# Score stores of a first attention pass moved from GpSimd's queue into SyncE's order of loads

## The chip, the cores and the metric

One Trainium2 chip runs the kernel on all of its 8 cores. Each core computes one element of the batch of 8 (4096 tokens of 1024 features), with the same program, and no core waits for another. The metric is device time in microseconds (us) of the slowest core; lower is better.

## The reference, cut to what matters

The reference is two layers. Only the attention of the first one is touched:

```
xn = layernorm(x)                      # x: (8, 4096, 1024)
f = xn @ W + b
e = einsum('bsd,btd->bst', f, f) + clip(|t - s|, 0, 10) * 0.01
out = einsum('bst,btd->bsd', softmax(e), f)
x = x + out + binarized_ffn(xn)
...                                    # layer 1: rotating cumulative attention and a tree-gated ffn
```

Since queries and keys are the same f, the matrix of scores e is symmetric before its bias, and the bias is symmetric too.

## The kernel before, in words

The whole work is one program for each engine, written out by hand, with semaphores between them; no scheduler orders anything. `stage_attn` is the attention of layer 0. It has two passes.

**First pass.** The 4096 tokens are 8 chunks (q = 0 to 7) of 512. For each chunk TensorE (`pe_prog`) first makes the projection f from the transposed normalized rows `xT` (L642, 8 units of 8 matmuls, each unit into one of four PSUM banks; ScalarE copies each to `fC`, L840), then the scores of the upper triangle: blocks (a, q) with a = 0 to q of 512 x 512, in four row groups of 128 (L657, one bank each). ScalarE (`copy_e`, L747) copies each group into `est`, a ring of four halves of 128 x 1024 float32; half n takes two groups. GpSimd adds the band of the bias where a half touches the diagonal (L495) and stores the half to DRAM, `e_dram` (L500, 72 stores of 512 KB), then issues loads of w1 with a cast to bf16 (L507), one for every third half. VectorE takes the maxima of each half (`maxima`). A half of the ring is free again when its store has landed (`st_e`) and its maxima are taken; `copy_e` waits for both.

Beside that the next chunk is prepared: SyncE (`sync_prog`) loads four tiles of x rows (L418), VectorE computes their statistics (`stats`, L887 and L888) while it works on the scores of the chunk two before, ScalarE takes the square roots (`root`, L734) between its first copies of the next projection, VectorE normalizes (`normalize`), TensorE transposes (`turn_x`, L563) and VectorE copies the result into `xT` (`keep_x`, L911). `xT` is a single buffer of one chunk. SyncE also stores it to DRAM (`xn_out`, L420, 1 MB), and the first `keep_x` of a chunk waits until the store of the chunk before has landed (`st_xT`).

**Second pass.** Strip s (of 8) needs all 8 blocks of its rows, 1 MB each, which SyncE loads back from `e_dram` into a ring of three buffers `ein` (L433), in the order `FILL[s]`; a load waits until both halves of the block are stored and until the buffer is free. Buffers 0 to 2 lie on the space of `fC` of chunks 0 to 2, so the first three loads wait for TensorE's last use of it (`pe_e`), the others for the exponentials of three loads before (`act_x`). The exponentials of strip 0 (`weigh`, L804) run on ScalarE during the scores of chunk 7, TensorE turns them (`turn_a`, L610) between its score groups, and the products with f follow (L693).

In `sync_prog` of before the order is: for each q the four tiles of chunk q + 1, then the store of `xT` of chunk q; after the last chunk all 64 loads of score blocks:

```
for q in range(NCH):
    if q + 1 < NCH:
        for s in range(4):
            i = 4 * (q + 1) + s
            sync.wait_ge(dve_n, i - 3)
            sync.dma_start(out=xt[:, s * D:(s + 1) * D], in_=x_dram[i * 128:(i + 1) * 128, :]).then_inc(ld_x[s], 16)
    sync.wait_ge(dve_tx, 4 * (q + 1))
    sync.dma_start(out=xn_out[:, :, q * 512:(q + 1) * 512], ...)
```

Of the kernel before, what the change touches and what calls it, by code (L numbers as in the profile page):

```python
# [18 lines left out]
D = 1024  # L19
# [3 lines left out]
NCH = 8  # L23
# [124 lines left out]
def _sb(a, b):  # L148

    return b * (b + 1) // 2 + a  # L150


def _fill_order(s):


    turned = [(t, True) for t in range(s + 1, NCH)]
    plain = [(t, False) for t in [s] + list(range(s))]
    out = []
    while turned or plain:
        if len(turned) >= len(plain):  # L160
            out.append(turned.pop(0))
        else:
            out.append(plain.pop(0))
    return out


FILL = [_fill_order(s) for s in range(NCH)]
# [102 lines left out]
def stage_attn(ctx, x_dram, xn_dram, e_dram, x1p_dram, s1_dram):  # L270
# [6 lines left out]
    def at(name, cols, dtype, off):  # L277
        return nc.alloc_sbuf_tensor_at("at_" + name, [128, cols], dtype, offset=base + off)
# [4 lines left out]
    xt = at("xt", 4 * D, F32, 144 * K)  # L283
    xn = at("xn", 2 * D, BF16, 160 * K)
    xT = at("xT", NKT * 512, BF16, 164 * K)
    est = at("est", 4 * 1024, F32, 172 * K)
# [33 lines left out]
    ein = [at("ein%d" % b, 2048, F32, (64 + 8 * b) * K) for b in range(3)]  # L320
# [4 lines left out]
    def sem(name):  # L325
        return es.enter_context(nc.semaphore("at_" + name))
# [12 lines left out]
    def use_e(e, q):  # L339
        return 8 * (q + 1) + e  # L340
# [3 lines left out]
    ld_x = [sem("ld_x%d" % b) for b in range(4)]  # L344
    st_xT = sem("st_xT")
    st_e = [sem("st_e%d" % b) for b in range(4)]
    ld_e = [sem("ld_e%d" % b) for b in range(3)]
    st_o = [sem("st_o%d" % b) for b in range(3)]
    pe_tx, pe_f, pe_tf, pe_e, pe_ct = sem("pe_tx"), sem("pe_f"), sem("pe_tf"), sem("pe_e"), sem("pe_ct")
    pe_mr, pe_t, pe_z, pe_c = sem("pe_mr"), sem("pe_t"), sem("pe_z"), sem("pe_c")  # L350
    act_sq, act_fe, act_tf = sem("act_sq"), sem("act_fe"), sem("act_tf")
    act_mr, act_x = sem("act_mr"), sem("act_x")
    dve_st, dve_ag, dve_rs, dve_n, dve_tx = sem("dve_st"), sem("dve_ag"), sem("dve_rs"), sem("dve_n"), sem("dve_tx")
# [3 lines left out]
    gp_0, gp_band, gp_z, gp_zp = sem("gp_0"), sem("gp_band"), sem("gp_z"), sem("gp_zp")  # L357
# [24 lines left out]
    def bands(a, b, r):  # L382

        lo = (4 * a + r) * 128 - 9 - 512 * b
        c0, c1 = max(lo, 128 * r if a == b else 0), min(lo + 146, 512)
        return (c0, c1 - c0, c0 - lo) if c1 > c0 else None

    def n_band(a, b, half):

        n = 0  # L390
        for q in range(b + 1):
            for p in range(q + 1):
                for h in range(2):
                    if (q, p, h) > (b, a, half):
                        continue
                    n += any(bands(p, q, r) for r in (2 * h, 2 * h + 1))
        return n

    def sync_prog(sync):
        d = ctx.t  # L400
        sync.dma_start(out=ident[:], in_=d["d_ident"]).then_inc(ld_id, 16)
        for i in range(4):
            sync.dma_start(out=xt[:, i * D:(i + 1) * D], in_=x_dram[i * 128:(i + 1) * 128, :]).then_inc(ld_x[i], 16)
        sync.dma_start(out=bcol[:], in_=d["d_b_col"]).then_inc(ld_c, 16)
        sync.dma_start(out=band[:], in_=d["d_band"]).then_inc(ld_c, 16)
        sync.dma_start(out=identf[:], in_=d["d_identf"]).then_inc(ld_c, 16)
        sync.dma_start(out=freq[:], in_=d["d_fr_col"]).then_inc(fg_const, 16)
        sync.dma_start(out=halfpi[:], in_=d["d_halfpi"]).then_inc(fg_const, 16)
        sync.dma_start(out=fg["binc"][:], in_=d["d_bin_col"]).then_inc(fg_const, 16)
        sync.dma_start(out=fg["paths"][:], in_=d["d_paths"]).then_inc(fg_const, 16)  # L410
        sync.dma_start(out=fg["need"][:], in_=d["d_need"]).then_inc(fg_const, 16)
        xn_out = xn_dram.rearrange("p (k t) -> p k t", k=NKT)
        for q in range(NCH):
            if q + 1 < NCH:
                for s in range(4):
                    i = 4 * (q + 1) + s
                    sync.wait_ge(dve_n, i - 3)
                    sync.dma_start(out=xt[:, s * D:(s + 1) * D], in_=x_dram[i * 128:(i + 1) * 128, :]).then_inc(ld_x[s], 16)  # L418
            sync.wait_ge(dve_tx, 4 * (q + 1))
            sync.dma_start(out=xn_out[:, :, q * 512:(q + 1) * 512],  # L420
                           in_=xT[:].rearrange("p (k t) -> p k t", k=NKT)).then_inc(st_xT, 16)
        for s in range(NCH):
            for pos, (t, turned) in enumerate(FILL[s]):
                g = 8 * s + pos
                a, b = min(s, t), max(s, t)
                for h in range(2):
                    n = 2 * _sb(a, b) + h
                    sync.wait_ge(st_e[n % 4], 16 * (n // 4 + 1))
                if g < 3:
                    sync.wait_ge(pe_e, 4 * _sb(g, 7) + 4)  # L430
                else:
                    sync.wait_ge(act_x, g - 2)
                sync.dma_start(out=ein[g % 3][:], in_=e_dram[_sb(a, b)]).then_inc(ld_e[g % 3], 16)  # L433
        sync.wait_ge(act_x, 8 * NCH)
        sync.dma_start(out=iota[:], in_=d["d_iota512_row"][0:1, :].partition_broadcast(128)).then_inc(fg_iota, 16)
    bl.sync(sync_prog)

    def pool_prog(gpsimd):
# [48 lines left out]
        for q in range(NCH):  # L487
            for a in range(q + 1):
                for h in range(2):
                    n = 2 * _sb(a, q) + h  # L490
                    gpsimd.wait_ge(act_fe, use_e(2 * n + 1, q) + 1)
                    todo = [(r, bands(a, q, r)) for r in (2 * h, 2 * h + 1) if bands(a, q, r)]
                    for m, (r, (c0, w, b0)) in enumerate(todo):
                        o = (n % 4) * 1024 + (r % 2) * 512 + c0
                        ins = gpsimd.tensor_add(out=est[:, o:o + w], in0=est[:, o:o + w], in1=band[:, b0:b0 + w])  # L495
                        if m == len(todo) - 1:
                            ins.then_inc(gp_band, 1)
                            n_b += 1
                            gpsimd.wait_ge(gp_band, n_b)
                    gpsimd.dma_start(out=e_dram[_sb(a, q)][:, h * 1024:(h + 1) * 1024],  # L500
                                     in_=est[:, (n % 4) * 1024:(n % 4 + 1) * 1024]).then_inc(st_e[n % 4], 16)
                    for p in range(2):
                        c = (n - 3 - 3 * p) // 6
                        if n == 6 * c + 3 + 3 * p and 0 <= c < 8:
                            if c >= 2:
                                gpsimd.wait_ge(act_s, 2 * (c - 2) + p + 1)
                            gpsimd.dma_start(out=w1s[c % 2][:, p * 2048:(p + 1) * 2048],  # L507
                                             in_=d["d_w1T"][:, (2 * c + p) * 2048:(2 * c + p + 1) * 2048]).then_inc(ld_s[c % 2][p], 16)
                    if q == NCH - 1 and a == 0 and h == 0:
                        for p in range(2):  # L510
                            gpsimd.wait_ge(st_s[p], 16 * 8)
                        gpsimd.wait_ge(pe_tx, NTT)
                        gpsimd.dma_start(out=b2bc[:], in_=d["d_b2_row"][0:1, :].partition_broadcast(128)).then_inc(ld_b2, 16)
# [20 lines left out]
        for s in range(NCH):  # L534
# [10 lines left out]
            for _, kind, n in sorted(order):  # L545
# [6 lines left out]
                else:  # L552
                    row(4 * s + n)
    bl.gpsimd(pool_prog)

    def pe_prog(tensor):
# [1873 lines left out]
```

## Time and profile before

| | us |
|---|---|
| median of 3 runs | 2412.74 (2411.97 to 2417.91) |
| the profiled execution: its own time | 2415.61 |
| its span, slowest core (core 5) | 2414.1 |
| spans of the 8 cores | 2402.3 to 2414.1 |
| TensorE busy | 2372.0 (98%) |
| VectorE busy | 1627.9 (67%) |
| ScalarE busy | 761.1 (32%) |
| GpSimd busy | 427.7 (18%) |
| first pass, chunks 0 to 7 | from 0 to about 412 |

The spans, the waits and the timeline are read on core 5, the slowest; "core 0" is named where it is meant. Times of a row are from the start of the span.

### The profile page before, as it was taken

To read this page: it belongs to the slowest core of one execution; us is meant where nothing else is said; L and a number is where in the kernel's file an instruction comes from. 1 tells how busy PE (TensorE), PEld (TensorE's weight loads), DVE (VectorE), ACT (ScalarE), POOL (GpSimd) and SP (SyncE) were. 2 spreads that over 40 slices of the span, in tenths; PEclk is the share of its full clock that TensorE was granted. 3 is DMA by queue.
4 is the path that set the end of the run, shared out by engine and by line. 5 is a ranking of instruction groups with operands and counts; after the bars stand their busy time and mean duration, and the time that the engine had idled before them with its cause. 6 is when DMAs were issued, how large, how long until landed. Compare 5 with 4: busy or idle time off the path is not lost.

```text
span 2414.1 us, 37413 instructions; the slowest of 8 cores (2402.3 to 2414.1 us)
## 1 busy us (share of the span) xinstructions
PE 2372.0 (98%) x12996; PEld 1224.1 (51%) x12996; DVE 1627.9 (67%) x2131; ACT 761.1 (32%) x1193; POOL 427.7 (18%) x523
## 2 busy tenths in 40 slices
PE   8999999999999999999999999999999999999999
PEld 5554444444444444444475765757444444444444
DVE  5666657455556683588687887878787776577562
ACT  3454456333332327502241422414212112112210
POOL 1111111223466820000000000000111221121000
PEclk9999999999999999999999999999999999999999
DMA  8898769777667659345427483143812202211210
GB/s 212 197 221 199 183 185 291 211 206 212 214 195 227 168 176 178 79 116 120 123 54 169 91 160 105 36 132 93 272 73 70 88 27 71 79 52 46 79 70 36
DMA packets 133241, 332.75 MB, mean 138 GB/s; under 512 B 42304, under 2 KB 63168, under 8 KB 122432
## 3 DMA queue, kind: packets, MB, share of 16 engines
q0 software_dynamic: 39904, 132.66, 25.9%
q1 hardware_dynamic: 85568, 190.35, 24.7%
q10 hardware_dynamic: 7584, 7.34, 1.1%
q8 instruction: 108, 1.77, 0.3%
q14 instruction: 77, 0.63, 0.1%
HBM read 259.01 MB, written 123.73 MB: 159 GB/s over the span
## 4 chain that ended last, share of the span: by engine, by line
PE 84%; DVE 5%; issue 3%; DMA 2%; POOL 2%; ACT 2%; DVEq 0%; ACTq 0%; SPq 0%; POOLq 0%
PE at_fe L693 15%; PE fg_ps L2161 9%; PE ff_ph L1578 8%; PE ff_po L1578 8%; PE at_fe L657 7%; PE ff_ph L1510 7%; PE at_fe L642 5%; PE fg_po L2177 4%; PE fg_pm L2177 4%; PE fg_ps L2142 4%; PE ff_ph L1519 3%; PE ff_po L1519 3%; PE fg_pm L2186 2%; PE fg_po L2186 2%; DMA e_h<-at_est 2%
## 5 line engine op out<-in xcount | busy, mean ns | idle before, releaser
L693 PE MATMUL at_fe<-at_fT,at_aT 128*128 128x512 bf16 x2048 | 453.6, 380 | 0.0
L693 PEld LDWEIGHTS at_fe<-at_fT,at_aT 128*128 128x128 bf16 x2048 | 198.8, 98 | 233.1 <-issue 6.3
L657 PE MATMUL at_fe<-at_fC 128*128 128x512 bf16 (+3 forms) x1152 | 236.8, 361 | 1.9 <-ACT at_fC L840 1.0
L2161 PE MATMUL fg_ps<-fg_xn,fg_win 128*128 128x512 bf16 x1024 | 230.2, 379 | 0.0
L2256 ACT ACTIVATE fg_acts<-fg_ps,fg_binc 128x512 bf16<-128x512 f32 x128 | 87.1, 687 | 444.0 <-DVE fg_dec L2344 437.4
L1510 PE MATMUL ff_ph<-ff_xc,ff_sw 128*128 128x512 bf16 x768 | 166.4, 379 | 1.4 <-ACT ff_hC L1682 1.4
L657 PEld LDWEIGHTS at_fe<-at_fC 128*128 128x128 bf16 x1152 | 108.5, 98 | 112.0 <-issue 3.8
L2161 PEld LDWEIGHTS fg_ps<-fg_xn,fg_win 128*128 128x128 bf16 x1024 | 100.2, 98 | 120.8
L2285 DVE TENSOR_TENSOR_SCAN fg_sums<-fg_ones,fg_carry,fg_prod 128x512 f32<-128x512 bf16 x128 | 154.0, 1264 | 1.6 <-POOL fg_carry L2124 1.6
L1704 ACT ACTIVATE ff_hC<-ff_ch,ff_b,at_a 128x512 bf16<-128x512 f32 x160 | 121.5, 806 | 95.7 <-DVE ff_ch L1821 90.0
L1446 POOL DMA_DIRECT2D ff_xo<-x x32 | 27.2, 872 | 660.5 <-DMA ff_xo<-x1p_h 660.5
L2328 DVE SCALAR_TENSOR_TENSOR fg_msk<-fg_pm,fg_need,fg_acts 128x512 bf16<-128x512 f32 x128 | 90.2, 746 | 74.2 <-PE fg_pm L2172 73.0
L819 ACT ACTIVATE at_aT<-at_ein 128x2048 bf16<-128x2048 f32 x36 | 68.8, 1910 | 199.8 <-DVE at_ein L993 190.9
L2118 POOL TENSOR_TENSOR fg_cprod<-fg_sums,fg_rot 128x2 f32<-128x2 f32 x28 | 53.7, 1919 | 412.8 <-DVE fg_sums L2285 412.8
L1510 PEld LDWEIGHTS ff_ph<-ff_xc,ff_sw 128*128 128x128 fp8e4 x768 | 75.0, 98 | 92.7 <-issue 2.5
L642 PE MATMUL at_fe<-at_xT,at_wn 128*128 128x512 bf16 x512 | 116.9, 390 | 4.3 <-ACT at_est L747 3.1
L1578 PE MATMUL ff_ph<-ff_sw,ff_hC 128*128 128x512 fp8e4 x512 | 114.7, 379 | 5.6 <-DVE ff_ch L1822 5.6
L747 ACT COPY at_est<-at_fe 128x512 f32<-128x512 f32 (+2 forms) x144 | 76.8, 550 | 127.7 <-PE at_fe L657 88.1
L2177 PE MATMUL fg_po<-fg_wout,fg_msk 128*128 128x512 bf16 x512 | 115.4, 379 | 0.2 <-DVE fg_xo L2320 0.2
L2177 PE MATMUL fg_pm<-fg_wout,fg_msk 128*128 128x512 bf16 x512 | 115.6, 379 | 0.0
L1578 PE MATMUL ff_po<-ff_sw,ff_hC 128*128 128x512 fp8e4 x512 | 114.4, 379 | 0.0
L2142 PE MATMUL fg_ps<-fg_xn,fg_wv 128*128 128x512 bf16 x512 | 113.1, 379 | 0.0
(237 smaller groups left out, 3749.0 us busy)
## 6 DMA issues: line engine op xcount, KB each, us to landing
at_ein<-e_h SPq DMA_DIRECT2D x64, 1024.0 KB, 7.5
e_h<-at_est POOLq DMA_DIRECT2D x72, 512.0 KB, 10.1
at_xt<-x SPq DMA_DIRECT2D x32, 512.0 KB, 7.5
x1p_h<-at_xr POOLq DMA_DIRECT2D x32, 512.0 KB, 5.1
ff_xo<-x1p_h SPq DMA_DIRECT2D x32, 512.0 KB, 5.2
ff_xo<-x POOLq DMA_DIRECT2D x32, 512.0 KB, 7.6
x_h<-ff_xo SPq DMA_DIRECT2D x32, 512.0 KB, 4.9
fg_xo<-x_h SPq DMA_DIRECT2D x32, 512.0 KB, 6.2
```

What stands on the lines that cost most here:

```text
L642: ins = tensor.matmul(bank(u), wn[:, o:o + 128], xT[:, k * 512:(k + 1) * 512], start=(k == 0), stop=(k == NKT - 1))
L657: ins = tensor.matmul(bank(u)[:, c:512], fC[:, a * 4096 + k * 512 + r * 128:a * 4096 + k * 512 + (r + 1) * 128], fC[:, q * 4096 + k * 512 ...
L693: ins = tensor.matmul(pfe[i % 2][:, n * 512:(n + 1) * 512], aT[s % 2][:, t * 2048 + b * 512 + r * 128:t * 2048 + b * 512 + (r + 1) * 128], ...
L1510: ins = tensor.matmul(ph[r % 4][:], sw1[:, o:o + 128], xc[:, xc_at(q) + k * 512:xc_at(q) + (k + 1) * 512], start=(k == 0), stop=(k == NKT ...
L1519: ins = tensor.matmul(out, weight(k), x(k), start=(k == 0), stop=(k == 3))
L1578: ins = tensor.matmul(bank(u, n), rows(j), signs(j), start=(j == 0), stop=(j == 15))
L1704: scalar.activation(out=hC(q)[:, r * 512:(r + 1) * 512], in_=ch[g % 2][:, half * 512:(half + 1) * 512], func=AF.Gelu, scale=a1[:, r:r + 1] ...
L2142: ins = tensor.matmul(ps[k % 4][:], wv[:, c * 1024 + k * 128:c * 1024 + (k + 1) * 128], xn[q % 2][:, c * 512:(c + 1) * 512], start=(c == 0 ...
L2161: ins = tensor.matmul(ps[j % 4][:], win[j // 4][:, o:o + 128], xn[q % 2][:, c * 512:(c + 1) * 512], start=(c == 0), stop=(c == NKT - 1))
L2177: ins = tensor.matmul((po if s % 2 == 0 else pm)[:, n * 512:(n + 1) * 512], msk[:, j * 512 + s * 128:j * 512 + (s + 1) * 128], wout[:, j * ...
L2186: ins = tensor.matmul((po if s % 2 == 0 else pm)[:, n * 512:(n + 1) * 512], rr[:, r0 + k * 512 + s * 128:r0 + k * 512 + (s + 1) * 128], wo ...
L2285: vector.tensor_tensor_scan(out=dst[:, k * 512:(k + 1) * 512], data0=ones[:], data1=src[:, k * 512:(k + 1) * 512], initial=carry[:, col:co ...
```

## The change

The stores of scores leave `pool_prog` and are issued by SyncE. SyncE's program becomes one order over loads of rows, stores of `xT`, stores of scores and the first eight loads of score blocks. A store of scores waits for ScalarE's second copy (`act_fe`) and, on the diagonal, for GpSimd's addition (`gp_band`). The four tiles of chunk q + 2 are issued after the first score store of chunk q; the store of `xT` of chunk q follows the last score store of chunk q - 1; the loads of the eight blocks of strip 0 are set between the score stores of chunk 7, ahead of its halves 3, 5, 6, 7, 8, 9, 11 and 13; the other 56 loads follow the last store. GpSimd keeps the band additions and the loads of w1.

```diff
--- before.py
+++ after.py
@@ -410,27 +410,46 @@
         sync.dma_start(out=fg["paths"][:], in_=d["d_paths"]).then_inc(fg_const, 16)
         sync.dma_start(out=fg["need"][:], in_=d["d_need"]).then_inc(fg_const, 16)
         xn_out = xn_dram.rearrange("p (k t) -> p k t", k=NKT)
+
+        def load_x(c):
+            for s in range(4):
+                i = 4 * c + s
+                sync.wait_ge(dve_n, i - 3)
+                sync.dma_start(out=xt[:, s * D:(s + 1) * D], in_=x_dram[i * 128:(i + 1) * 128, :]).then_inc(ld_x[s], 16)
+
+        def load_e(g):
+            s, t = g // 8, FILL[g // 8][g % 8][0]
+            a, b = min(s, t), max(s, t)
+            for h in range(2):
+                n = 2 * _sb(a, b) + h
+                sync.wait_ge(st_e[n % 4], 16 * (n // 4 + 1))
+            if g < 3:
+                sync.wait_ge(pe_e, 4 * _sb(g, 7) + 4)
+            else:
+                sync.wait_ge(act_x, g - 2)
+            sync.dma_start(out=ein[g % 3][:], in_=e_dram[_sb(a, b)]).then_inc(ld_e[g % 3], 16)
+
+        load_x(1)
         for q in range(NCH):
-            if q + 1 < NCH:
-                for s in range(4):
-                    i = 4 * (q + 1) + s
-                    sync.wait_ge(dve_n, i - 3)
-                    sync.dma_start(out=xt[:, s * D:(s + 1) * D], in_=x_dram[i * 128:(i + 1) * 128, :]).then_inc(ld_x[s], 16)
             sync.wait_ge(dve_tx, 4 * (q + 1))
             sync.dma_start(out=xn_out[:, :, q * 512:(q + 1) * 512],
                            in_=xT[:].rearrange("p (k t) -> p k t", k=NKT)).then_inc(st_xT, 16)
-        for s in range(NCH):
-            for pos, (t, turned) in enumerate(FILL[s]):
-                g = 8 * s + pos
-                a, b = min(s, t), max(s, t)
+            for a in range(q + 1):
                 for h in range(2):
-                    n = 2 * _sb(a, b) + h
-                    sync.wait_ge(st_e[n % 4], 16 * (n // 4 + 1))
-                if g < 3:
-                    sync.wait_ge(pe_e, 4 * _sb(g, 7) + 4)
-                else:
-                    sync.wait_ge(act_x, g - 2)
-                sync.dma_start(out=ein[g % 3][:], in_=e_dram[_sb(a, b)]).then_inc(ld_e[g % 3], 16)
+                    n = 2 * _sb(a, q) + h
+                    if a == 0 and h == 1 and q + 2 < NCH:
+                        load_x(q + 2)
+                    if q == NCH - 1:
+                        for g in range(8):
+                            if 2 * a + h == (3, 5, 6, 7, 8, 9, 11, 13)[g]:
+                                load_e(g)
+                    sync.wait_ge(act_fe, use_e(2 * n + 1, q) + 1)
+                    if any(bands(a, q, r) for r in (2 * h, 2 * h + 1)):
+                        sync.wait_ge(gp_band, n_band(a, q, h))
+                    sync.dma_start(out=e_dram[_sb(a, q)][:, h * 1024:(h + 1) * 1024],
+                                   in_=est[:, (n % 4) * 1024:(n % 4 + 1) * 1024]).then_inc(st_e[n % 4], 16)
+        for g in range(8, 8 * NCH):
+            load_e(g)
         sync.wait_ge(act_x, 8 * NCH)
         sync.dma_start(out=iota[:], in_=d["d_iota512_row"][0:1, :].partition_broadcast(128)).then_inc(fg_iota, 16)
     bl.sync(sync_prog)
@@ -497,8 +516,6 @@
                             ins.then_inc(gp_band, 1)
                             n_b += 1
                             gpsimd.wait_ge(gp_band, n_b)
-                    gpsimd.dma_start(out=e_dram[_sb(a, q)][:, h * 1024:(h + 1) * 1024],
-                                     in_=est[:, (n % 4) * 1024:(n % 4 + 1) * 1024]).then_inc(st_e[n % 4], 16)
                     for p in range(2):
                         c = (n - 3 - 3 * p) // 6
                         if n == 6 * c + 3 + 3 * p and 0 <= c < 8:
```

SyncE from its first load that waits, chunks 0 and 1; `at_xt` are rows of x, `xnC_h` is the stored `xT`, `e_h` the scores in DRAM. Before:

```order
L418 DMA at_xt_84<-x 128x1024 [waits at_dve_n] x4
L420 DMA xnC_h<-at_xT_86 1024x1x512 [waits at_dve_tx]
L418 DMA at_xt_84<-x 128x1024 [waits at_dve_n] x4
L420 DMA xnC_h<-at_xT_86 1024x1x512 [waits at_dve_tx]
L418 DMA at_xt_84<-x 128x1024 [waits at_dve_n] x4
```

SyncE at the same place, now:

```order
L418 DMA at_xt_84<-x 128x1024 [waits at_dve_n] x4
L435 DMA xnC_h<-at_xT_86 1024x1x512 [waits at_dve_tx]
L449 DMA e_h<-at_est_87 128x1024 [waits at_act_fe,at_gp_band]
L418 DMA at_xt_84<-x 128x1024 [waits at_dve_n] x4
L449 DMA e_h<-at_est_87 128x1024 [waits at_act_fe,at_gp_band]
L435 DMA xnC_h<-at_xT_86 1024x1x512 [waits at_dve_tx]
L449 DMA e_h<-at_est_87 128x1024 [waits at_act_fe]
L418 DMA at_xt_84<-x 128x1024 [waits at_dve_n] x4
L449 DMA e_h<-at_est_87 128x1024 [waits at_act_fe,at_gp_band] x3
L435 DMA xnC_h<-at_xT_86 1024x1x512 [waits at_dve_tx]
```

The second four tiles (chunk 2) now stand behind a score store, and each store of `xT` behind all score stores of the chunk before.

SyncE in chunk 7, now, from the store of its `xT` on; before, all loads of `at_ein` stood on SyncE with nothing between them, and the score stores on GpSimd:

```order
L435 DMA xnC_h<-at_xT_86 1024x1x512 [waits at_dve_tx]
L449 DMA e_h<-at_est_87 128x1024 [waits at_act_fe] x3
L430 DMA at_ein0_120<-e_h 128x2048 [waits at_st_e2,at_st_e3,at_pe_e]
L449 DMA e_h<-at_est_87 128x1024 [waits at_act_fe] x2
L430 DMA at_ein1_121<-e_h 128x2048 [waits at_st_e2,at_st_e3,at_pe_e]
L449 DMA e_h<-at_est_87 128x1024 [waits at_act_fe]
L430 DMA at_ein2_122<-e_h 128x2048 [waits at_st_e0,at_st_e1,at_pe_e]
L449 DMA e_h<-at_est_87 128x1024 [waits at_act_fe]
L430 DMA at_ein0_120<-e_h 128x2048 [waits at_st_e0,at_st_e1,at_act_x]
```

A load of a block now waits its turn behind three to fourteen score stores, and a score store behind the waits of the loads ahead of it.

## Rows read from the trace of the kernel before

**Rows 1.** The page, busy time of each engine.
```profile
PE 2372.0 (98%) x12996; PEld 1224.1 (51%) x12996; DVE 1627.9 (67%) x2131; ACT 761.1 (32%) x1193; POOL 427.7 (18%) x523
```
**Rows 2.** Spans of the cores and their granted clock.
```profile
core 0: 2402.3 us, clock 0.998
...
core 5: 2414.1 us, clock 0.996
```
**Rows 3.** TensorE's waits, first 900 us: total, times, longest.
```profile
PE at_fe L642 <- ACT at_est L747: 3.1, 2, 2.6
```
**Rows 4.** Timeline of TensorE: start, us, instruction, idle time before it.
```profile
46.70 13.98 PE L642 MATMUL at_fe<-at_xT,at_wn 128*128 128x512 bf16 x64
...
63.88 0.61 PE L563 MATMUL at_tx<-at_ident,at_xn 128*128 128x128 bf16 x8
...
112.38 13.98 PE L642 MATMUL at_fe<-at_xT,at_wn 128*128 128x512 bf16 x64
...
155.58 13.98 PE L642 MATMUL at_fe<-at_xT,at_wn 128*128 128x512 bf16 x64
...
205.69 3.62 PE L642 MATMUL at_fe<-at_xT,at_wn 128*128 128x512 bf16 x16
211.86 12.21 PE L642 MATMUL at_fe<-at_xT,at_wn 128*128 128x512 bf16 x48 [2.56 <-ACT at_est L747]
...
271.28 10.80 PE L642 MATMUL at_fe<-at_xT,at_wn 128*128 128x512 bf16 x48 [0.56 <-ACT at_est L747]
...
410.79 0.61 PE L610 MATMUL at_tx<-at_ident,at_a 128*128 128x128 bf16 x8 [2.30 <-DVE at_aT L1006]
```
**Rows 5.** ScalarE's waits, 0 to 600 us.
```profile
ACT at_est L747 <- DMA e_h<-at_est: 35.8, 19, 5.5
```
**Rows 6.** Timeline of SyncE's queue, chunk 0.
```profile
38.33 2.83 SPq L418 DMA_DIRECT2D at_xt<-x  x4
45.52 0.54 SPq L420 DMA_DIRECT2D xnC_h<-at_xT  x1
```
**Rows 7.** Timeline of GpSimd, the stores of chunk 0.
```profile
45.90 0.58 POOL L500 DMA_DIRECT2D e_h<-at_est  x1 [0.57 <-POOL at_est L495]
48.74 0.58 POOL L500 DMA_DIRECT2D e_h<-at_est  x1 [0.56 <-POOL at_est L495]
```
**Rows 8.** Stretches: length, busy of PE, PEld, DVE, ACT, POOL, clock, DMA share, GB/s.
```profile
40.00:48.00 8.00, 8.00 (x87) 5.87 (x85) 5.67 (x11) 5.21 (x8) 1.98 (x5) 1.00 0.95 285
...
97.00:122.00 25.00, 25.00 (x143) 12.93 (x142) 20.48 (x35) 11.82 (x21) 6.36 (x13) 1.00 0.93 209
132.00:166.00 34.00, 34.00 (x196) 17.32 (x194) 26.27 (x43) 19.68 (x28) 7.90 (x16) 1.00 0.98 212
176.00:216.00 40.00, 37.44 (x192) 18.06 (x191) 29.92 (x46) 18.95 (x29) 8.86 (x18) 0.96 1.01 209
```
**Rows 9.** Timeline of VectorE and ScalarE, statistics and roots of chunk 2.
```profile
47.63 0.69 DVE L887 BATCH_NORM_STATS2 at_st<-at_xt 128x6 f32<-128x512 f32 x1
...
54.57 0.21 DVE L890 BATCH_NORM_AGGREGATE at_st<-at_st 128x2 f32<-128x12 f32 x1
...
54.93 0.30 ACT L734 ACTIVATE at_sd<-at_st,at_epsc 128x2 f32<-128x2 f32 x1 [3.19 <-DVE at_rs L895]
```
**Rows 10.** The page, DMA issues: KB each, median us to landing.
```profile
xnC_h<-at_xT SPq DMA_DIRECT2D x8, 1024.0 KB, 18.2
```
**Rows 11.** Chunk 7: the second block's load, its exponentials, the fifth score store.
```profile
L433 SPq DMA_DIRECT2D at_ein<-e_h x1: 333/333/333, 363.3 to 363.3; - x1
...
DMA to landing us min/median/max: 7.8/7.8/7.8
...
368.76 0.53 POOL L500 DMA_DIRECT2D e_h<-at_est  x1 [3.78 <-ACT at_est L747]
...
373.79 0.72 ACT L804 ACTIVATE at_a<-at_ein,at_nm 128x512 bf16<-128x512 f32 x1
```

## The prediction

> **What bounds the kernel now.** I read the page first, then the spans of the cores, TensorE's waits in the first 900 us, its timeline there, and last the queues around the edit. The page says that TensorE is busy for 98% of the span [rows 1]: whatever the change does must show as idle time or as slow matmuls of TensorE. The spans say which cores count: the profiled core 5 takes 2414.1 us and core 0 takes 2402.3 us with the same program [rows 2]. So some 12 us of the slowest core are disturbances that other cores don't have. In the first pass core 5 has one kind of idle time that the edited stores can cause, 3.1 us in two pieces [rows 3], at the start of the projections of chunks 5 and 6 [rows 4]: ScalarE cannot copy the last scores out of PSUM because their staging buffer is still being stored. Each piece costs more than its length. The 48 matmuls behind the 2.56 us of idle time take 12.21 us. Undisturbed, 64 take 13.98 and 16 of them 3.62, which leaves 10.5 for 48 when the overlap of 0.17 at the joint is counted. So 2.56 us of idle time cost 2.56 + 1.7 = 4.2 us, a factor of 1.65; the piece of 0.56 has 10.80 behind it and costs 0.8. I price every new idle time of TensorE at 1.65 times its length.
>
> ScalarE itself waits 35.8 us for stores of scores on core 5 [rows 5], but TensorE sees only those 3.1 of it. That is the first caution: most of what the stores cost today is hidden.
>
> **The change part by part.** (1) 72 issues of stores leave GpSimd and go to SyncE. GpSimd is 18% busy and nobody waits for its issuing, so the time freed there is worth 0. On SyncE an issue takes about as long [rows 6, 7] and SyncE computes nothing: 0.
>
> (2) **The loads of x rows come later.** Before, the four tiles of chunk 2 are issued at 38.33 us, as soon as their buffers are free [rows 6]. Now they stand behind the first score store of chunk 0, which follows the band addition at 45.90 us [rows 7]: 7.6 us later, and on the same queue behind that store. The stretch 40 to 48 us, filled with these four tiles, moves 285 GB/s [rows 8], so 512 KB take some 1.9 us. The last tile, there by about 48 us today, comes at 48.0 + 7.6 + 1.9 = 57.5 us. VectorE begins the statistics of these tiles at 47.63 us and ends those of the last one at 54.57 + 0.21 = 54.8; ScalarE's square root of the last pair waits for them and begins at 54.93 [rows 9]. The last tile's statistics take 1.6 us, so the root moves to 57.5 + 1.6 = 59.1 us, and the third copy of the projection behind it ends at 60.1. TensorE's projection of chunk 1 begins at 46.70 us with 1.73 us for each unit of 8 matmuls [rows 4]. Its seventh unit, due at 46.70 + 6 x 1.73 = 57.1, needs the bank that this third copy empties. Idle time: 3.0 us, on every core; times 1.65 it is **+5.0 us**. TensorE doesn't wait for x rows today, so a later load can't gain. The bounds are 0 (the tiles come 3 us sooner than I reckon) and 8.3 (they come 2 us later). Chunks from 1 on have more score work between the load and the statistics; I take 0 there.
>
> (3) **The store of the transposed chunk comes later.** Now store q goes out behind all score stores of chunk q-1. The last of these is issued 2.0 us after the next projection begins (48.74 against 46.70 [rows 4, 7]), so this one goes out at 2.6. VectorE may not overwrite the tile until it has landed, and TensorE's third group of transposes, at 63.88 or 17.2 us after the projection began, needs VectorE's first copy (0.7 us). Deadline: 16.5 us after the projection's start, 13.9 us for the transfer. On the page the transfer has a median of 18.2 us [rows 10], but beside score stores, which are absent here. So I count the DMA engines' work instead. From the first score store of a chunk until the engines fall quiet they work 0.93 x 25 = 23.3 us (chunk 2), 0.98 x 34 = 33.3 us (chunk 3) and 1.01 x 40 = 40.4 us (chunk 4) [rows 8]. The four x tiles, which went ahead of these stretches, now fall into them: 0.95 x 8 = 7.6 us more. The work ends at 97 + 30.9 = 127.9, 132 + 40.9 = 172.9 and 176 + 48.0 = 224.0 us; the deadlines are 112.38, 155.58 and 205.69 plus 16.5, that is 128.9, 172.1 and 222.2 [rows 4]. Late by -1.0, 0.8 and 1.8. I take 2.6 us of idle time in all, and nothing for chunks 2 and 6: 2.6 x 1.65 = **+4.3 us**. TensorE doesn't wait for this store today, so the lower bound is 0; the upper one is the page's median everywhere, (18.2 - 13.9) x 5 x 1.65 = 35 us.
>
> (4) **The score stores.** They no longer stand behind the casting loads of w1 on GpSimd's queue, but behind the x tiles on SyncE's, and the sum of bytes is the same while the engines are at 0.98 to 1.01 in these stretches. At the end of a chunk there is more left to move than before, by 7.6 us of x tiles less some 4 to 5 us for the store that left. I take **0** for the two pieces of today's idle time: they stay. The bounds are -5.0 (4.2 + 0.8) and about as much on the other side. For the queue, the rows of a score store and of an x load show issue times of 0.58 and 0.7 us and no sign of a blocked GpSimd [rows 6, 7]. The Trainium skill (SBUF — State Buffer, section on the two separate sides) warns of the opposite: while VectorE runs a two-port operation, GpSimd can't write the descriptors of its DMAs, and the cure is SyncE's or ScalarE's queue. By that rule all landings would shorten and part 4 would be -5.0; rival B holds that case.
>
> (5) **The last chunk.** The load of the second score block was issued at 363.3 us and took 7.8, and its exponentials began at 373.79 [rows 11], so it had 2.7 us to spare. It now stands behind the fifth score store of the chunk, 368.76 [rows 11]: on its queue alone it lands some 2 us late. Against it, the first loads of strip 1 no longer compete with the last score stores. TensorE's 2.30 us of idle time at 410.79 [rows 4] could shrink. I take **0**, bounds -4 and +6.
>
> Sum: 5.0 + 4.3 + 0 + 0 = +9.3 us. On the profiled execution's own 2415.61 us that is 2424.9; it lies 2.9 above the median of the runs, so the forecast for the median is **2422 us**.
>
> **The rivals.** A, the forecast: late rows and slightly late chunk stores; chance 0.42, its own range 2415 to 2432. B, **faster**: score stores land sooner once they don't share GpSimd's queue with casting loads, the chunk store runs in the quiet stretch of the projection, and the x tiles come in time. Then the two pieces (5.0 us) and half of the stall at 410.79 go, and the slowest core approaches the undisturbed ones: 2412.7 - 5.0 - 3 = 2405, with core 0's 2402.3 as floor. For it speaks that four cores already run without these pieces; it decides if the last x tile lands before 54.5 us and the chunk store takes under 13.9 us. Chance 0.20. C, **no change**: the stall in chunk 1 comes (+5.0) and the two pieces go (-5.0), or neither: 2413. Chance 0.23. D, the chunk store as a bound in every chunk: at its present median it gives 2412.7 + 5.0 + 35 = 2453, at half that lateness 2435. Chance 0.15. The Trainium skill (DMA: Bandwidth & Descriptors, Issuing engines are not separate DMA queues) says that all queues run on the same 16 engines and interleave, so that spreading saves only issue time; by that rule the move alone is worth 0, as in C.
>
> **How the numbers follow.** A measurement of this kernel can tell 0.3%, 7.2 us, from no change: below 2405.5 is faster, above 2420 slower. Faster: B, 0.20, and 0.01 from C. Same: the other 0.22 of C and a quarter of A, 0.10: 0.32. Slower: the rest of A, 0.32, and D, 0.15: 0.47. The range goes from 2403 (B) to 2440 (A and D at half its lateness), and leaves out what lies beyond on D's side.
>
> **What would show it.** In the new profile: the x loads of chunk 2 near 46.5 us and TensorE idle near 57 us for about 3 us, on all eight cores (part 2); VectorE's first copy of a chunk waiting for the chunk store near 172 and 222 us, and TensorE's transposes behind it (part 3); ScalarE's waits for score stores at the chunks' ends about as today (part 4); the exponentials of the second block waiting for their load (part 5). If all cores end below 2405 us, parts 2 and 3 are wrong and B holds. If TensorE waits for the chunk store in each of five chunks, D holds.

## The result and the profile after

The changed kernel takes 2425.1 us (median of 6 runs) against 2412.6 before: ratio 1.0043, 95% interval [1.0031, 1.0055]. It is slower by about 0.4%. The ratio leaves out two of the six executions of the changed kernel and one of before, in which the cores of one die show a lower granted clock and the time is longer. The forecast was 2422, the range 2403 to 2440. The profiled execution took 2424.4 us, 8.8 more than the profiled one of before; the forecast had +9.3. The views of after are read on core 3, its slowest, and those of before in the rows above on core 5; other cores are named. Cores differ much in how long they wait, so where a size matters I give the mean over the 8 cores, from the same views.

The page's first row and two cores; TensorE's busy time and VectorE's are nearly as before [rows 1], so the time is idle time and slow matmuls:

```profile
PE 2370.6 (98%) x12996; PEld 1224.3 (51%) x12996; DVE 1624.2 (67%) x2131; ACT 760.6 (31%) x1193; POOL 388.3 (16%) x451
```

```profile
core 3: 2422.9 us, clock 0.997
...
core 6: 2411.9 us, clock 0.997
```

TensorE's waits in the first 900 us (total, times, longest); against [rows 3], the copy of the scores has made way for the copy of the projection:

```profile
PE at_fe L659 <- ACT at_fC L857: 7.9, 3, 3.4
...
PE at_tx L599 <- DVE at_aT L1032: 3.8, 1, 3.8
...
PE at_fe L659 <- ACT at_est L764: 1.9, 1, 1.9
```

**Where the time went.** I cut the first pass at the start of each projection and take the mean over the 8 cores, from the timelines of TensorE. "Tail" runs from the projection of chunk 7 to the row sums of strip 0 (L713 before, L730 after). A chunk with no idle time that the stores or loads cause takes 29.4, 36.3, 43.2, 50.1, 57.0 and 63.9 us (chunks 1 to 6). In the table below, chunk n is the stretch from its projection to the next, and "end" is the mean and the slowest core's time of the row sums.

| kernel | ch. 1 | 2 | 3 | 4 | 5 | 6 | tail | end, mean (slowest) |
|---|---|---|---|---|---|---|---|---|
| before | 29.3 | 36.3 | 43.3 | 50.1 | 57.6 | 65.0 | 101.0 | 428.4 (434.3) |
| after | 35.0 | 37.7 | 44.2 | 50.3 | 57.2 | 64.0 | 105.0 | 438.5 (443.1) |

On the mean core that is +5.7, +1.4, +0.9, +0.1, -0.3, -1.0 and +3.9, and -0.5 up to the projection of chunk 1: +10.1 us (+8.8 on the slowest core). Most of the loss lies in three places: the rows of x in chunk 1, a smaller repeat of it in chunk 2, and the last chunk. The +0.9 at the end of chunk 3 is borne by cores 0, 3, 5 and 7 alone, the same four that stall by some 2 us in chunk 2.

**Chunk 1: the rows of x.** SyncE's queue (start, us, instruction), beside [rows 6]. The four tiles now stand behind the first score store:

```profile
44.52 0.34 SPq L449 DMA_DIRECT2D e_h<-at_est  x1
44.95 2.18 SPq L418 DMA_DIRECT2D at_xt<-x  x4
47.37 0.36 SPq L449 DMA_DIRECT2D e_h<-at_est  x1
47.81 0.54 SPq L435 DMA_DIRECT2D xnC_h<-at_xT  x1
```

VectorE's statistics and ScalarE's roots, beside [rows 9]; in brackets the idle time before and what ended it:

```profile
53.27 0.69 DVE L904 BATCH_NORM_STATS2 at_st<-at_xt 128x6 f32<-128x512 f32 x1 [6.44 <-DMA at_xt<-x]
...
60.68 0.21 DVE L907 BATCH_NORM_AGGREGATE at_st<-at_st 128x2 f32<-128x12 f32 x1
```

```profile
56.97 0.30 ACT L751 ACTIVATE at_sd<-at_st,at_epsc 128x2 f32<-128x2 f32 x1 [8.49 <-DVE at_st L907]
...
61.04 0.30 ACT L751 ACTIVATE at_sd<-at_st,at_epsc 128x2 f32<-128x2 f32 x1 [3.20 <-DVE at_rs L912]
```

And TensorE: first the projection of chunk 1 in its three pieces, then the same wait in chunk 2, then the end of chunk 3's scores:

```profile
45.81 8.80 PE L659 MATMUL at_fe<-at_xT,at_wn 128*128 128x512 bf16 x40
57.99 1.89 PE L659 MATMUL at_fe<-at_xT,at_wn 128*128 128x512 bf16 x8 [3.38 <-ACT at_fC L857]
62.05 5.30 PE L659 MATMUL at_fe<-at_xT,at_wn 128*128 128x512 bf16 x16 [2.18 <-ACT at_fC L857]
...
95.58 3.61 PE L659 MATMUL at_fe<-at_xT,at_wn 128*128 128x512 bf16 x16 [2.29 <-ACT at_fC L857]
...
166.78 9.44 PE L659 MATMUL at_fe<-at_xT,at_wn 128*128 128x512 bf16 x43 [1.91 <-ACT at_est L764]
```

Read upwards: TensorE waits for ScalarE's copy out of PSUM, ScalarE's program stands at a square root, the root waits for VectorE's statistics, these for rows that were asked for 6.6 us later (44.95 against 38.33). Counted from the projection of chunk 0 and on the mean core, the first tile is asked for at 23.2 us against 15.7, and the last one is there at 35.4 against 25.3. There are two roots and so two stalls, 3.38 + 2.18 = 5.56 us on this core, and the 16 matmuls behind the second take 5.30 us where [rows 4] has 3.62 for 16. The chunk is 7.6 us longer than undisturbed here (37.0 against 29.4), 1.37 times the idle time. Over the 8 cores the idle time is 2.8 to 5.6 us, 3.8 in the mean, and the chunk 5.7 longer, 1.5 times as much.

**Score stores and the chunk store.** ScalarE's waits for score stores in the first 600 us were 35.8 us on core 5 before [rows 5] and are 16.8 on core 3 now. That pair flatters the change, for before they go from 7.2 to 35.8 us by core: the means over the 8 cores are 19.2 and 9.9. The store of `xT`, with a median of 18.2 us on core 5 before [rows 10], has one of 9.2 on core 3; the means of the 8 medians are 15.3 and 10.7:

```profile
ACT at_est L764 <- DMA e_h<-at_est: 16.8, 5, 5.2
```

```profile
DMA to landing us min/median/max: 5.4/9.2/15.2
```

VectorE does wait for the chunk store in chunk 4 on all eight cores, for 1.9 to 5.1 us (and in chunk 6 on core 1, 3.3 us). On the four cores without the stall at 166 (1, 2, 4 and 6) TensorE sees 0.2 to 0.44 us of it. Core 1:

```profile
175.07 1.29 DVE L928 COPY at_xT<-at_tx 128x1024 bf16<-128x1024 bf16 x2 [5.05 <-DMA xnC_h<-at_xT]
```

```profile
175.90 0.61 PE L580 MATMUL at_tx<-at_ident,at_xn 128*128 128x128 bf16 x8 [0.44 <-DVE at_xT L928]
```

The stretches of [rows 8] on core 3 (the last three columns are clock, DMA share, GB/s):

```profile
40.00:48.00 8.00, 8.00 (x87) 5.90 (x85) 4.04 (x8) 5.58 (x9) 1.59 (x4) 1.00 0.36 69
...
97.00:122.00 25.00, 24.86 (x178) 14.20 (x176) 15.47 (x22) 10.96 (x17) 2.13 (x5) 1.00 0.59 177
132.00:166.00 34.00, 32.73 (x213) 17.64 (x210) 19.43 (x27) 16.16 (x21) 1.29 (x3) 1.00 0.72 182
176.00:216.00 40.00, 39.86 (x240) 20.57 (x237) 25.45 (x35) 20.21 (x29) 1.86 (x4) 1.00 0.76 234
```

The quiet stretch at 40 to 48 is the loads that have gone. In the last one 234 GB/s go with a share of 0.76, where before 209 went with 1.01; the last section has the same over 8 cores.

**The tail.** Block loads and score stores in SyncE's queue, then ScalarE's exponentials (the first row loads the table), then TensorE:

```profile
366.83 0.32 SPq L430 DMA_DIRECT2D at_ein<-e_h  x1
369.77 4.63 SPq L449 DMA_DIRECT2D e_h<-at_est  x2
374.60 0.32 SPq L430 DMA_DIRECT2D at_ein<-e_h  x1
```

```profile
375.42 1.28 ACT L821 ACT_TABLE_LOAD   x1 [1.41 <-DMA at_ein<-e_h]
...
382.81 0.72 ACT L821 ACTIVATE at_a<-at_ein,at_nm 128x512 bf16<-128x512 f32 x1 [1.74 <-DMA at_ein<-e_h]
```

```profile
379.90 0.61 PE L627 MATMUL at_tx<-at_ident,at_a 128*128 128x128 bf16 x8 [1.38 <-ACT at_a L821]
...
423.20 0.49 PE L641 MATMUL at_tx<-at_ident,at_a 128*128 128x128 bf16 x6 [1.26 <-ACT at_a L805]
...
430.98 0.63 PE L599 MATMUL at_tx<-at_identf,at_cm 128*128 128x128 f32 x4 [3.84 <-DVE at_aT L1032]
```

The second block was issued at 374.60, where [rows 11] has the load at 363.3. Part of that is the later start of the chunk: counted from the projection of chunk 7, on the mean core, it is asked for at 36.7 us against 31.2, and the first load of strip 1 at 86.8 against 72.1. ScalarE's waits for blocks on core 3 (total, times, longest), before and then after:

```profile
ACT at_a L804 <- DMA at_ein<-e_h: 1.8, 1, 1.8
```

```profile
ACT at_a L821 <- DMA at_ein<-e_h: 10.6, 5, 3.7
...
ACT at_a L805 <- DMA at_ein<-e_h: 2.6, 1, 2.6
ACT L821 <- DMA at_ein<-e_h: 1.4, 1, 1.4
```

So core 3 waited once for a block, 1.8 us in all, and now seven times, 14.6. Inside the tail the mean over the 8 cores goes from 0.6 to 11.4 us, and TensorE's idle time there from 6.3 to 9.5. ScalarE's waits for score stores in the tail go the other way, from 7.6 us to none.

### The profile page after: what moved, and what is told of

Read it like the earlier page. It is cut to its first block, busy times and chain, and to the rows that moved or that the text cites. A ratio compares the mean times of both kernels' runs of the same rounds, so it can differ in the third digit from the quotient of the medians.

```text
span 2422.9 us, 37508 instructions; the slowest of 8 cores (2411.9 to 2422.9 us)
## 1 busy us (share of the span) xinstructions
PE 2370.6 (98%) x12996; PEld 1224.3 (51%) x12996; DVE 1624.2 (67%) x2131; ACT 760.6 (31%) x1193; POOL 388.3 (16%) x451
## 4 chain that ended last, share of the span: by engine, by line
PE 82%; DVE 6%; issue 3%; DMA 3%; ACT 2%; POOL 2%; DVEq 0%; SPq 0%; ACTq 0%; POOLq 0%
PE at_fe L710 15%; PE fg_ps L2178 9%; PE ff_ph L1595 8%; PE ff_po L1595 8%; PE at_fe L674 7%; PE ff_ph L1527 7%; PE fg_po L2194 4%; PE fg_pm L2194 4%; PE fg_ps L2159 4%; PE at_fe L659 4%; PE ff_po L1536 2%; PE ff_ph L1536 2%; PE fg_pm L2203 2%; PE fg_po L2203 2%; DMA at_ein<-e_h 1%
## 5 line engine op out<-in xcount | busy, mean ns | idle before, releaser
L2178 PEld LDWEIGHTS fg_ps<-fg_xn,fg_win 128*128 128x128 bf16 x1024 | 100.2, 98 | 120.8
```

The costliest lines, as they stand in the source:

```text
L2178: ins = tensor.matmul(ps[j % 4][:], win[j // 4][:, o:o + 128], xn[q % 2][:, c * 512:(c + 1) * 512], start=(c == 0), stop=(c == NKT - 1))
```

## The experiments

Eleven runs of nine new kernels, of a repeat and of the changed kernel, in three groups, each group on one chip beside the kernel before (medians 2414.5, 2414.7, 2414.9). Ratios are to before. A chunk's time on the mean core scatters by some tenths of a us, the tail by about 1 us (single cores of before: 98.4 to 103.8). Chunks and tails below are means over the 8 cores of one profiled execution. The theory: **lateness of three kinds of transfer costs, the queue itself does not**; the rivals put the cost on the shared queue.

**1. Late rows alone (part 2), undone and done.** In the changed kernel the load moves ahead of the chunk's score stores:

```diff
+            if q + 2 < NCH:
+                load_x(q + 2)
             for a in range(q + 1):
...
-                    if a == 0 and h == 1 and q + 2 < NCH:
-                        load_x(q + 2)
```

> The changed kernel with one thing undone: the four tiles of chunk q+2 are issued ahead of the score stores of chunk q, not behind the first of them. Late rows (my theory): the chunk-1 projection loses its two pieces of idle time on TensorE, so chunk 1 takes 29.4 us again on all cores (33.7 to 37.0 in the changed kernel), chunk 2 takes 36.3 again, and the time falls by 5 to 9 us, to 2416 to 2420. Rival, the queue itself: the score stores on SyncE's queue are what delays the tiles and the copies, so chunk 1 stays at 34 to 37 us and the time stays within 2 us of 2425.

Measured: 1.0024 [1.0013, 1.0036]. Chunks 1 and 2 are back at 29.3 and 36.3, so the rows of x are the cause there. But chunk 4 rises to 53.1: the rest did not stay still. The tail, 105.5, keeps its loss. On core 0 the chunk store issued at 159.45 is late (queue, VectorE, TensorE):

```profile
159.45 0.70 SPq L435 DMA_DIRECT2D xnC_h<-at_xT  x1
```

```profile
175.81 1.29 DVE L928 COPY at_xT<-at_tx 128x1024 bf16<-128x1024 bf16 x2 [8.09 <-DMA xnC_h<-at_xT]
```

```profile
176.65 1.01 PE L580 MATMUL at_tx<-at_ident,at_xn 128*128 128x128 bf16 x8 [3.48 <-DVE at_xT L928]
```

It landed about 16.3 us after its issue, against the 13.9 that the prediction allowed. This is the late chunk store of part 3, which the late rows of x had hidden.

The other way round, before with GpSimd's stores in place and only the rows held back:

```diff
             if q + 1 < NCH:
+                if q:
+                    n = 2 * _sb(0, q - 1)
+                    sync.wait_ge(act_fe, use_e(2 * n + 1, q - 1) + 1)
+                    if any(bands(0, q - 1, r) for r in (0, 1)):
+                        sync.wait_ge(gp_band, n_band(0, q - 1, 0))
                 for s in range(4):
```

> The kernel before, score stores still on GpSimd, with one wait added on SyncE: the four tiles of chunk q+2 wait until the first score half of chunk q is ready for its store. Late rows: the late issue alone is enough, chunk 1 takes 33 to 37 us instead of 29.4 on all cores, and the time rises by 4 to 9 us. Rival, the queue itself: the tiles don't stand behind a store here and land some 2 us sooner than in the changed kernel, chunk 1 stays under 31 us and the time within 2 us of the kernel before.

Measured: 1.0073 [1.0047, 1.0100], 17 to 18 us, more than the 4 to 9 that were expected. Chunk 1 takes 35.7 us, as in after, and without any shared queue: the late issue is enough. What goes beyond chunk 1 is in chunks 3 to 6, which take 222.6 us together against 215.7 in after. The two kernels differ there in more than the queue, since this one also asks for the chunk store early, up to 43 us before the projection, and that store then takes 28 to 37 us in chunks 3 to 6 on the mean core. So the difference can't be put down to separate queues.

**2. Late chunk store alone (part 3).** Before, with the store held until the last scores of the chunk before are ready (and the row loads kept early):

```diff
+            if q:
+                n = 2 * _sb(q - 1, q - 1) + 1
+                sync.wait_ge(act_fe, use_e(2 * n + 1, q - 1) + 1)
+                sync.wait_ge(gp_band, n_band(q - 1, q - 1, 1))
             sync.dma_start(out=xn_out[:, :, q * 512:(q + 1) * 512],
```

> The kernel before with the store of the transposed chunk q held back until the last score half of chunk q-1 is ready, as in the changed kernel; the rows are loaded as early as before. The prediction's part 3: VectorE's first copy waits for that store in chunks 3 and 4 and the time rises by some 4 us. Rival (what the changed kernel's profile suggests, where no transpose waits for it): the store lands in the quiet stretch of the projection, no transposes wait, and the time stays within 2 us, or falls by 1 to 5 us where the score stores at the ends of chunks 4 and 5 then have more room.

Measured: 1.0034 [1.0016, 1.0053]. Chunk 4 takes 55.0 us (+4.9), with VectorE on all cores waiting 7.1 to 8.2 us for the store near 174 us; chunk 5 59.0. So the lateness of this store costs once the rows of x are early, and on separate queues as well (with one queue, in the run above, the sum of chunks 3 to 6 is 217.4 against 221.6 here).

Then both early, the chunk store of chunk q + 1 right behind the first score store of chunk q:

```diff
+                    if a == 0 and h == 0 and q + 1 < NCH:
+                        store_xT(q + 1)
```

> The changed kernel with the x tiles ahead of the score stores and the store of the transposed chunk back behind the first score store of the chunk before; all score stores on SyncE. Late chunk store: the 3 us that chunk 4 lost in the kernel with early x tiles alone (53.1 against 50.1 us) are gone, chunks 1 to 6 take 29.4, 36.3, 43.2, 50.1, 57.0 and 63.9 us on most cores, and only the tail stays at 105: time 2416 to 2419. Rival, score stores behind the chunk store in one queue: chunks 3 to 5 end with ScalarE waiting for stores and take 1 to 4 us longer than that.

Measured: 1.0022 [1.0002, 1.0042]. Chunk 4 is back at 50.1, as the theory has it; chunk 3 rises from 43.2 to 44.3, which is the rival at its lower edge, and the tail, 104.7, keeps its loss.

**3. The tail (part 5).** Three runs. Late block loads with separate queues: before, with each of the first nine loads (eight of strip 0, one of strip 1) held to its place among the scores of after:

```diff
+                k = (3, 5, 6, 7, 8, 9, 11, 13)[g] if g < 8 else 16
+                if g < 9:
+                    sync.wait_ge(act_fe, use_e(2 * (2 * _sb(0, 7) + k - 1) + 1, 7) + 1)
```

> The kernel before with the first nine loads of score blocks held back to the places that they have in the changed kernel (ahead of halves 3, 5, 6, 7, 8, 9, 11, 13 of chunk 7, the ninth behind the last half), score stores still on GpSimd. Late blocks: the stretch from the start of the chunk-7 projection to the row sums of strip 0, 98.4 to 103.8 us by core in the kernel before and 103.0 to 106.7 in the changed one, grows by 2 to 5 us, and the time by as much. Rival, the queue itself: block loads and score stores in one queue are what costs there, and this kernel stays at 101 us on average and within 2 us of the kernel before.

Measured: 1.0010 [1.0000, 1.0020], tail 101.7 (+0.7, within the scatter). This much lateness alone is not it; but it is not all the lateness of after, as the end of this part shows. Separate queues in the last chunk and early loads: the changed kernel with the 16 stores of chunk 7 on GpSimd, on semaphores of their own, and the block loads on SyncE with no score store of chunk 7 among them, so as early as in before:

```diff
                     if q == NCH - 1:
-                        for g in range(8):
-                            if 2 * a + h == (3, 5, 6, 7, 8, 9, 11, 13)[g]:
-                                load_e(g)
+                        continue
...
+                    if q == NCH - 1:
+                        gpsimd.dma_start(out=e_dram[_sb(a, q)][:, h * 1024:(h + 1) * 1024],
+                                         in_=est[:, (n % 4) * 1024:(n % 4 + 1) * 1024]).then_inc(ld_w[n % 4], 16)
```

> The changed kernel with the 16 score stores of chunk 7 back on GpSimd's queue and the block loads alone on SyncE's, as early as before; chunks 0 to 6 as changed. One queue for both (theory of the tail after the runs so far): the stretch from the start of the chunk-7 projection to the row sums goes back from 105 to 101 us on average, and the time falls by 3 to 5 us against the changed kernel. Rival, the late start of chunk 7 and what runs after it: the stretch stays at 104 to 106 us.

Measured: 1.0030 [1.0019, 1.0041], tail 100.2 (105.0 in after). And one queue with earlier places, (2, 4, 6, 6, 7, 8, 10, 12):

> The changed kernel with the block loads set as early as their waits allow without holding a store (ahead of halves 2, 4, 6, 6, 7, 8, 10, 12 instead of 3, 5, 6, 7, 8, 9, 11, 13), still one queue. Late blocks: the stretch from the chunk-7 projection to the row sums falls from 105 to 102 us. One queue for both: it stays within 1 us of 105, since a block load of 1 MB then stands ahead of a score store instead.

Measured: 1.0035 [1.0019, 1.0051], tail 99.8; on the slowest core its chunk 3 took 51.7 us. The rival, a cost of the shared queue at any place, falls. Either half undone takes the loss away: it needs late places and one queue together. How far ScalarE waits for blocks inside the tail says more (means over the 8 cores; issues counted from the projection of chunk 7):

| kernel | 1st load issued | 4th | 9th | waits for blocks | TensorE idle | tail |
|---|---|---|---|---|---|---|
| before | 23.9 | 40.5 | 72.1 | 0.6 | 6.3 | 101.0 |
| late places, separate queues | 28.5 | 46.5 | 82.5 | 8.1 | 7.2 | 101.7 |
| early places, one queue | 25.1 | 42.4 | 81.5 | 4.2 | 6.1 | 99.8 |
| rows and chunk store early, late places, one queue | 29.0 | 48.7 | 86.9 | 12.8 | 9.2 | 104.7 |
| after | 29.0 | 49.3 | 86.8 | 11.4 | 9.5 | 105.0 |

So the same places mean later loads in the shared queue, by 2 to 3 us at the fourth load and 4 at the ninth, since a load or a store there also waits behind what stands ahead of it. The waits grow with it. Whether this added lateness is all that the shared queue does in the tail is not shown; no run has separate queues and loads as late as in after.

**4. The queue alone.** Both transfers early and chunk 7's stores on GpSimd, so that only 56 stores change queue:

> The score stores of chunks 0 to 6 on SyncE, those of chunk 7 on GpSimd, and x tiles, chunk stores and block loads issued as early as in the kernel before: the change of queue without any later load. If the queue itself is a gain (rival B of the prediction), chunks 4 to 6 are undisturbed on all cores, 50.1, 57.0 and 63.9 us, the stretch of chunk 7 takes 101, and the time is 3 to 7 us below the kernel before. If the queue is worth nothing, the time is within 2 us of the kernel before, with TensorE waiting for the staging buffer at the ends of chunks 4 to 6 on some cores as before.

Measured: 0.9997 [0.9987, 1.0007]. The same kernel again:

> The same kernel as queue_only, because two cores of its profile ran at a lower granted clock. Theory (the move of the 56 stores of chunks 0 to 6 to SyncE is worth nothing while nothing comes later): ratio 0.998 to 1.001; chunks 5 and 6 at 57.1 and 64.1 us on the mean core against 57.6 and 64.9 before. Rival (the move frees the chunk's ends and is worth the two pieces of idle time): ratio 0.996 to 0.998.

Measured: 0.9999 [0.9989, 1.0009]. The move is worth nothing that can be measured, and its parts show why. Chunk 6 takes 64.1 us against 65.0 and chunk 5 57.3 against 57.6, as the rival hoped, but chunk 3 takes 45.5 against 43.3 (in a profiled execution of 2419.0 us, 3.3 above this run's median). Core 5, queue, ScalarE and TensorE:

```profile
131.76 0.33 SPq L454 DMA_DIRECT2D e_h<-at_est  x1
132.78 0.53 SPq L437 DMA_DIRECT2D xnC_h<-at_xT  x1
137.00 27.27 SPq L454 DMA_DIRECT2D e_h<-at_est  x7
```

```profile
156.51 1.07 ACT L774 COPY at_est<-at_fe 128x512 f32<-128x512 f32 x2 [8.77 <-DMA e_h<-at_est]
```

```profile
157.24 2.72 PE L684 MATMUL at_fe<-at_fC 128*128 128x256 bf16 x16 [3.70 <-ACT at_est L774]
```

A chunk store of 1 MB, ahead of seven score stores in the one queue, makes these late at the chunk's end. The first three of the seven take 19.4, 16.6 and 16.0 us to land on this core. In before, on GpSimd's queue beside the same early chunk store, these three take 10.1, 9.3 and 11.6, and in SyncE's queue with the chunk store late (the first run of this section) 6.2, 3.4 and 5.4. Issued late the chunk store costs in chunk 4, issued early in chunk 3. A split of it was not tried.

**5. Everything early in one queue, and the changed kernel once more.** The candidate to beat both:

> SyncE's one queue as in the change, with all three kinds of transfer early: rows of x ahead of the chunk's score stores, the store of the transposed chunk behind the first score store of the chunk before, and the block loads of strip 0 ahead of halves 2, 4, 6, 6, 7, 8, 10 and 12 of chunk 7. Theory (lateness costs, the queue itself nothing; in the last chunk only lateness and a shared queue together cost): chunks 0 to 6 take 24.4, 29.4, 36.4, 43.3, 50.2, 57.1 and 64.0 us from projection to projection on the mean core, the last chunk to the row sums 100 to 101 us, ratio to before 0.997 to 1.001. Rival (one queue costs in the last chunk whatever the places): the last stretch takes 104 to 105 us as in the run with only the first two early, ratio 1.002.

Measured: 2415.3 us, 1.0008 [0.9981, 1.0035]; chunks 29.3, 36.3, 44.2, 50.1, 57.2, 64.0, tail 99.7, end 426.7 (slowest 431.0). Chunk 3 missed the 43.3 that was expected, and the rival's tail of 104 to 105 did not come. It is no faster than before by what can be measured, though its first pass ends 1.7 us earlier on the mean core.

> The changed kernel once more, on the same chip as the other two, to fix how far it stands from them. Expected: ratio 1.003 to 1.0055, chunk 1 about 35 us and the last stretch about 105 us on the mean core.

Measured: 2429.6 us, 1.0073 [1.0047, 1.0099], above what was expected and above the first figure; chunk 1 34.9, chunk 2 38.0, chunk 3 44.7, chunk 4 50.7, tail 104.7. Here the chunk store's 0.7 to 1.7 us reach TensorE on the same kind of cores. The kernel with all three early is 14 us faster than the changed one on the same chip.

## Why the prediction was right or wrong

**The total** (+9.3 against +8.8 in the profiled executions and +12.5 in the medians) came out right, but with luck: of the 4.3 us of part 3 almost nothing came (+0.1 in chunk 4), and part 5, where I had 0, brought 3.9 in its place.

**Part 1**, issues at 0: nothing contradicts it; the two runs of the queue alone give 0.9997 and 0.9999.

**Part 2**, rows of x, +5.0: the chain of waits was right in each link, and chunk 1 cost +5.7. Inside, two sizes were off: I saw one stall of 3.0 us and there were two, since the first pair's root is late as well as the last's, together 3.8 us on the mean core and 5.56 on core 3; and the factor was 1.5 on the mean core and 1.37 on core 3 rather than 1.65. "I take 0" for later chunks missed: chunk 2 waits at the same root, 2.29 us on core 3, +1.4 on the mean core.

**Part 3**, chunk store, +4.3: the mechanism was right and the size was not. The first late piece (+0.8 us at chunk 4) is there as 0.2 to 0.44 us of idle time on four cores; the second (1.8 us at chunk 5) is absent. The step that failed is the reckoning of DMA work: I took the share of busy time times the stretch as work and added 7.6 us of x tiles to it. Over chunk 4 the changed kernel moves as much as before (231 against 232 GB/s on the mean core) at a smaller share, 0.86 against 0.94. With the rows of x late, the projection's stretch is quiet, and the store of chunk 4 lands in 10.0 to 13.2 us, under my 13.9. With the rows early it takes 13.8 to 16.3 in one queue and 15.7 to 16.8 on separate queues, and costs 2.9 and 4.9 us. So parts 2 and 3 were not a sum: the first, while it lasts, removes most of the second. Rival D fell by the same rows.

**Part 4**, chunk ends: "they stay" missed. They went (chunks 5 and 6, -1.3 on the mean core, within the bound of -5.0), and a piece of 1.1 to 1.9 us came at chunk 3's end on four cores. With nothing late the ratio is 0.9999, as in rival C. The Trainium skill (DMA: Bandwidth & Descriptors, Issuing engines are not separate DMA queues) says that all queues run on the same 16 engines and that spreading saves only issue time; for the total, the two queue-only runs agree. Within a queue the order did matter: behind the 1 MB chunk store a score store took up to 19.4 us, against 10.1 on GpSimd's queue beside the same chunk store. The Trainium skill (SBUF — State Buffer, SBUF: two separate sides) says that GpSimd's descriptors wait while VectorE runs a two-port operation. The gain of 5.0 us that the prediction drew from it is not in the queue-only runs, and the landings of score stores hardly shorten (8.1 against 8.4 us, means of the 8 cores' medians). Whether GpSimd's issues were ever held back, no run tells.

**Part 5**, tail, 0: missed by +3.9, inside its bounds of -4 and +6. The late second block was named, but 368.76 + 7.8 = 376.6 is 2.8 us behind 373.79, not 2, and a term of that size was set to 0 against a gain in strip 1 that did not come: its first load is issued 14.7 us later in the chunk than before. That the delay goes on through the chunk, seven waits on core 3 where there had been one, was not seen.

**Rival B** needed rows of x in time; they were not. The run with everything early meets its conditions, and even that reaches 1.0008 [0.9981, 1.0035], not 2405 (0.997).

## What to carry to other kernels

In a queue that is shared, ask for each transfer who waits for it and how long before it can be issued: here rows of x came late by 7.5 us and more and score blocks by 5 to 15, and the changed kernel lost 10 to 15 us, while the move of 56 stores with nothing late cost nothing that can be measured. In the queue itself, ask what small transfers stand behind a large one. Test a late transfer both ways, alone in the old kernel and undone in the new: one lateness can hide another, and the terms then do not add. And where a serial engine holds a short step (a square root) between copies that a faster engine needs, the deadline of its inputs is that of the copies.

## What was not expected of the hardware

The DMA share of a stretch is no measure of the work in it. In the two stretches shown above, from 176 to 216 us, core 5 of before moves 209 GB/s at a share of 1.01 and core 3 of after 234 GB/s at 0.76; from 132 to 166 us it is 212 at 0.98 and 182 at 0.72. Those are two cores at different points of their chunks; on the mean of the 8 cores, with each chunk taken from its projection to the next, the effect is smaller and of the same sign: chunk 4 232 GB/s at 0.94 and 231 at 0.86, chunk 5 215 at 0.89 and 219 at 0.82. Bytes for each unit of share rise by some 9 and 10%.

The landings of score stores shorten too (the page's DMA issues, before on core 5 and after on core 3: KB each, median us):

```profile
e_h<-at_est POOLq DMA_DIRECT2D x72, 512.0 KB, 10.1
```

```profile
e_h<-at_est SPq DMA_DIRECT2D x72, 512.0 KB, 7.0
```

Here too the two cores make it look large. The means of the 8 cores' medians are:

| kernel | score store lands in | share, 44 to 412 us | GB/s |
|---|---|---|---|
| before | 8.4 | 0.82 | 214 |
| queue alone moved | 8.1 | 0.81 | 214 |
| after | 7.5 | 0.75 | 210 |
| before, chunk store late | 6.6 | 0.79 | 209 |
| before, rows of x late | 10.7 | 0.77 | 207 |

So it is not the queue. The late chunk store goes with shorter landings, late rows alone with longer ones, and both with a smaller share. That transfers which overlap less are each shorter and count less busy time would fit the late chunk store, but not the late rows; the cause is not shown.
